# Four-layer graph network: layer 3's score columns beside the feature weights, two batches of six heads, and two reorderings

**Trace summary.** How to read it: one execution, slowest core, us unless ns; L and a number is a source line. 1 busy time by engine, 2 the same in 40 slices (tenths; PEclk the granted TensorE clock), 3 DMA queues, 4 the chain that set the end, 5 groups by cost and what they waited for, 6 DMA issues and landing times.

```text
span 448.6 us, 6606 instructions
## 1 busy us (share of the span) xinstructions
PE 427.1 (95%) x2539; PEld 373.6 (83%) x2539; DVE 334.1 (74%) x700; ACT 248.6 (55%) x372; POOL 11.2 (2%) x30
## 2 busy tenths in 40 slices
PE   8999999999999999999999998999979999989972
PEld 7888888889889889898899877878868888779962
DVE  6888798795885887977875565875598982654785
ACT  7864874745756647546585421244467753225930
POOL 1000000000000000000000001020000000010001
PEclk9999999999999999999999999999999999999985
DMA  8968758368276383482752052434447420000001
GB/s 293 349 237 255 251 192 296 110 212 249 68 248 209 105 270 118 159 259 80 256 210 72 26 159 73 133 106 140 164 156 241 143 72 0 1 1 1 0 2 70
DMA packets 25279, 67.15 MB, mean 150 GB/s; under 512 B 2144, under 2 KB 2208, under 8 KB 25248
## 3 DMA queue, kind: packets, MB, share of 16 engines
q1 hardware_dynamic: 25104, 66.71, 45.6%
q10 hardware_dynamic: 144, 0.02, 0.0%
HBM read 65.94 MB, written 0.79 MB: 149 GB/s over the span
## 4 chain that ended last, share of the span: by engine, by line
PE 83%; DVE 10%; ACT 3%; issue 2%; POOL 1%; POOLq 0%; DVEq 0%
PE heads_ps L1299 25%; PE acc_ps L1327 24%; PE heads_ps L1408 11%; PE acc_ps L1351 4%; PE acc_ps L1299 3%; PE misc_ps L1358 2%; PE misc_ps L1437 2%; PE misc_ps L1378 2%; DVE stats L926 1%; PE heads_ps L1444 1%; DVE w_lo L808 1%; PE acc_ps L1549 1%; PE heads_ps L1641 1%; DVE product L855 1%; DVE z L1027 1%
## 5 line engine op out<-in xcount | busy, mean ns | idle before, releaser
L808 DVE TENSOR_TENSOR w_lo<-w_raw,w_hi 128x2304 fp32r<-128x2304 f32 (+1 forms) x48 | 109.4, 2287 | 18.0 <-ACT w_hi L516 17.9
L516 ACT ACTIVATE w_hi<-w_raw 128x2304 fp32r<-128x2304 f32 (+1 forms) x48 | 91.3, 1909 | 17.7 <-PE heads_ps L1299 13.6
L1299 PE MATMUL heads_ps<-w_hi,xt_hi 128*128 128x512 f32 x216 | 63.5, 357 | 0.0
L1299 PE MATMUL heads_ps<-w_hi,xt_lo 128*128 128x512 f32 x216 | 62.1, 351 | 0.0
L1299 PE MATMUL heads_ps<-w_lo,xt_hi 128*128 128x512 f32 x216 | 61.6, 348 | 0.0
L1327 PE MATMUL acc_ps<-w_hi,z_hi 128*128 128x512 f32 x216 | 47.5, 341 | 1.7 <-ACT z_hi L585 1.7
L899 DVE SCALAR_TENSOR_TENSOR z<-heads_ps,bias_one,z 128x256 f32<-128x256 f32 x64 | 27.7, 478 | 25.8 <-ACT z L577 25.8
L1327 PE MATMUL acc_ps<-w_lo,z_hi 128*128 128x512 f32 x216 | 46.5, 337 | 0.0
L1327 PE MATMUL acc_ps<-w_hi,z_lo 128*128 128x512 f32 x216 | 46.4, 337 | 0.0
L572 ACT ACTIVATE z<-heads_ps,bias_neg 128x256 f32<-128x256 f32 x64 | 26.6, 467 | 26.4 <-PE heads_ps L1408 26.4
L1327 PEld LDWEIGHTS acc_ps<-w_lo,z_hi 128*128 128x128 f32 x216 | 36.8, 188 | 4.9
(11 more groups left out here) (196 smaller groups left out, 696.7 us busy)
## 6 DMA issues: line engine op xcount, KB each, us to landing
w_raw<-in_L_gnn_W SPq DMA_DIRECT2D x32, 1152.0 KB, 5.7
w_raw<-in_L_gnn_W SPq DMA_DIRECT2D x16, 768.0 KB, 4.7
homes<-in_L_gnn_a_src SPq DMA_DIRECT2D x9, 384.0 KB, 5.2
homes<-in_L_gnn_a_dst SPq DMA_DIRECT2D x9, 384.0 KB, 6.8
w_raw<-in_L_gnn_W SPq DMA_DIRECT2D x6, 384.0 KB, 6.2
xb<-in_L_gnn_b SPq DMA_DIRECT2D x6, 384.0 KB, 4.9
homes<-in_L_gnn_att_src SPq DMA_DIRECT2D x4, 256.0 KB, 4.3
homes<-in_L_gnn_att_dst SPq DMA_DIRECT2D x4, 256.0 KB, 5.4
```

What stands on the lines that cost most here:

```text
L516: act.activation(w_hi[:, u % SLOTS, 0:size], w_raw[:, u % RAWS, 0:size], ACT.Copy).then_inc(split_hi, 1)
L808: dve.tensor_tensor(w_lo[:, j, 0:size], w_raw[:, u % RAWS, 0:size], w_hi[:, j, 0:size].bitcast(F32), ALU.subtract).then_inc(split_lo, 1)
L1299: ins = pe.matmul(to[:, q:q + size], x_part[:, k, tile_k], w_part[:, o + q:o + q + size], start=opens and not (shared and t == 1 and n == ...
```

**Starting point.**

| what | value |
|---|---|
| time, median of 3 | 449.97 us (449.96 to 450.15) |
| the profiled execution's own time | 450.44 us |
| its span | 448.6 us |
| mean granted TensorE clock | 0.984 |
| TensorE matmuls busy | 427.1 us (95%) |
| VectorE busy | 334.1 us (74%) |
| ScalarE busy | 248.6 us (55%) |
| chain that ended last | PE 83%, DVE 10%, ACT 3%, issue 2% |

**Computes.**

```python
def _L3_gnn_ref(h, src, dst, W, attn_l, attn_r, W_res):
    hv = h.reshape(n, H, DIN)                       # n = 256, H = 12, DIN = 64
    ft = jnp.einsum('nhd,od->nho', hv, W)
    a1 = jnp.sum(ft * attn_l, axis=-1)
    a2 = jnp.sum(ft * attn_r, axis=-1)
    e = jax.nn.leaky_relu(a1[src] + a2[dst], negative_slope=NEG_SLOPE)
    m = jax.ops.segment_max(e, dst, num_segments=n)
    w = jnp.exp(e - m[dst])
    denom = jax.ops.segment_sum(w, dst, num_segments=n)
    alpha = w / jnp.maximum(denom[dst], 1e-16)
    agg = jax.ops.segment_sum(alpha[:, :, None] * ft[src], dst, num_segments=n)
    res = jnp.einsum('nhd,od->nho', hv, W_res)
    return jax.nn.relu((agg + res).reshape(n, H * DOUT))

# _gat_layer of layers 0 and 2, applied twice with an elu between:
    h = (x @ W).reshape(N, H, C)
    al_s = jnp.einsum('nhc,hc->nh', h, a_src)
    al_d = jnp.einsum('nhc,hc->nh', h, a_dst)
    e = jax.nn.leaky_relu(al_s[src] + al_d[dst], NEG_SLOPE)
    # softmax over the edges of one dst, then the weighted sum of h[src]
```

**Patch.** Layer 3: the score weights become four more columns of each block of w3 (132 columns, one copy of w3 per block), and the 12 separate score matmuls (6 for each tile) go; features and scores of half a tile are released together, copied by ScalarE, and VectorE then takes the scores. The heads are finished in two batches of six. Of the first batch only the inverse and the scaling stand ahead of the last two weights; its residual, addition and statistics come after. The last residual products go ahead of the aggregation of head 10. The statistics are taken over 384 columns at a time, and tile 0's variance comes before tile 1's addition. Small layer 3 tiles move into memory that was in use before.

Layer 2: the second head's scores are spread before the first head's aggregation, its Exp and count come before the first head's ELU, and its attention is turned inside the third head's product.

Start: 4 clearing matmuls instead of 16; 5 counting chunks, the first pair of blocks of x turned, 4 more chunks, the other two pairs; 5 chunks behind each block of the first product instead of 4.

```diff
-    EARLY, BETWEEN, PER_BLOCK = 7, 4, 4
-    LEAD = EARLY + 2 * BETWEEN
+    EARLY, LEAD, PER_BLOCK = 5, 9, 5
 
     behind = [range(LEAD + PER_BLOCK * k, min(LEAD + PER_BLOCK * (k + 1), EC)) for k in range(KD)]
 
     stepped = [c for c in range(LEAD) if c % 3 < 2]
-    for k, steps_here in enumerate((2, 3, 3, 3)):
+    for k, steps_here in enumerate((2, 3, 3, 3, 3)):
...
+        WIDE = P + 4
+        w3 = sb("w3", [P, KD, WIDE])
         w3res = sb("w3res", [P, P])
-        w3_att = sb("w3_att", [P, KD, 4])
...
-        WARM_START, WARM_SCORES, WARM_SOFTMAX, WARM_NORM = 16, 8, 13, 10
+        CLEARED, WARM_SCORES, WARM_SOFTMAX, WARM_NORM = 4, 8, 13, 10
...
+        def wide_ps(t, b):
+
+            return heads_ps[:, (2 * t + b) * BANK:(2 * t + b) * BANK + KU * WIDE].rearrange("p (k n) -> p k n", k=KU)
+
+
+        batches3 = [(0, HG), (HG, H3)]
+        late_ps = acc_ps[:, 0:2 * BANK].rearrange("p (t n) -> p t n", t=T)[:, :, 0:HG * C3]
...
             copy_attention(H0 + 1)
+            exps(H0 + 2)
             elu(L2, 0)
             high_half(u + 3)
-            exps(H0 + 2)
+            copy_attention(H0 + 2)
             copy_h(L2, 2, 0)
             high_half(u + 4)
             copy_h(L2, 2, 1)
             high_half(u + 5)
-            copy_attention(H0 + 2)
             high_half(u + 6)
...
-                act.wait_ge(ft3_done, t + 1)
-                act.activation(ft3[:, t, :, 0:C3], heads_ps[:, 2 * t * BANK:2 * t * BANK + D]
-                               .rearrange("p (h c) -> p h c", h=H3), ACT.Copy).then_inc(ft3_ready, 1)
+                for b in range(2):
+                    act.wait_ge(ft3_done, 2 * t + b + 1)
+                    act.activation(ft3[:, t, b * HG:(b + 1) * HG, 0:C3].rearrange("p (k c) n -> p k c n", c=2),
+                                   wide_ps(t, b)[:, :, 0:P].rearrange("p k (c n) -> p k c n", c=2), ACT.Copy)\
+                        .then_inc(ft3_ready, 1)
...
-                    dve.tensor_copy(w3[q, q], turned[q, NB:NB + C3])
+                    for k in range(KD):
+                        dve.tensor_copy(w3[q, k, q], turned[q, NB:NB + C3])
                     dve.tensor_copy(w3res[q, q], turned[q, NB + C3:NB + 2 * C3])
                     scored = w3_scores[q, :].rearrange("p (e k c) -> p k e c", e=2, c=2)
-                    ins = dve.tensor_copy(w3_att[q, :, c:c + 3:2], scored[:, :, :, c])
+                    ins = dve.tensor_copy(w3[q, :, P + c:P + c + 3:2], scored[:, :, :, c])
...
             softmax_max(H0 + 2, looped)
             low_half(u + 2)
-            elu_sum(L2, 0, 0)
-            elu_sum(L2, 0, 1)
-            z_low(L2, 0, 0)
-            z_low(L2, 0, 1)
+            head_count(L2, 1, looped)
+            elu(L2, 0)
             low_half(u + 3)
-            head_count(L2, 1, looped)
             scores(H0 + 3, C2, 0)
             scores(H0 + 3, C2, 1)
             low_half(u + 4)
...
-            dve.wait_ge(scored3, 1)
             for t in range(T):
-                ins = dve.tensor_copy(score3[:, t, :, :].rearrange("p e (k c) -> p e k c", c=2),
-                                      scored_ps[:, t, :, :].rearrange("p k (e c) -> p e k c", e=2))
+                for b in range(2):
+                    dve.wait_ge(ft3_ready, 2 * t + b + 1)
+                    ins = dve.tensor_copy(score3[:, t, :, b * HG:(b + 1) * HG].rearrange("p e (k c) -> p e k c", c=2),
+                                          wide_ps(t, b)[:, :, P:WIDE].rearrange("p k (e c) -> p e k c", e=2))
             ins.then_inc(score3_ready, 1)
...
-            def finish3(b):
-
+            def sums_of(b):
                 low, high = batches3[b]
-                hs, cols = slice(low, high), slice(low * C3, high * C3)
-                sums = sums_ps(low, high)
-                dve.wait_ge(agg3_done, high)
+                return slice(low, high), slice(low * C3, high * C3), sums_ps(low, high)
+
+            def invert3(b):
+
+                hs, _, sums = sums_of(b)
+                dve.wait_ge(agg3_done, hs.stop)
                 for t in range(T):
                     ins = dve.tensor_scalar(denom3[:, t, hs], sums[:, t, :, C3], ATT_EPS, None, ALU.max)
                 ins.then_inc(denom3_ready, 1)
                 dve.wait_ge(denom3_ready, b + 1)
                 dve.reciprocal(rdenom3[:, :, hs], denom3[:, :, hs]).then_inc(rdenom3_ready, 1)
+
+            def scale3(b, t):
+                hs, cols, sums = sums_of(b)
                 dve.wait_ge(rdenom3_ready, b + 1)
-                for t in range(T):
-                    inverse = rdenom3[:, t, hs].rearrange("p (h a) -> p h a", a=1).broadcast_to([P, high - low, C3])
-                    dve.tensor_tensor(y[:, t, cols].rearrange("p (h c) -> p h c", c=C3), sums[:, t, :, 0:C3], inverse,
-                                      ALU.mult).then_inc(scaled3, 1)
+                inverse = rdenom3[:, t, hs].rearrange("p (h a) -> p h a", a=1).broadcast_to([P, HG, C3])
+                dve.tensor_tensor(y[:, t, cols].rearrange("p (h c) -> p h c", c=C3), sums[:, t, :, 0:C3], inverse,
+                                  ALU.mult).then_inc(scaled3, 1)
+
+            def add3(b, t):
+
+                _, cols, _ = sums_of(b)
                 if b:
-                    dve.wait_ge(res3_done, T + b)
+                    dve.wait_ge(res3_done, T + 1)
                 else:
                     dve.wait_ge(res3_ready, T)
-                residual = late_ps[b - 1] if b else xb[:, :, cols]
-                for t in range(T):
-                    dve.wait_ge(scaled3, T * b + t + 1)
-                    dve.tensor_tensor(y[:, t, cols], y[:, t, cols], residual[:, t, :], ALU.add).then_inc(summed3, 1)
-                for t in range(T):
-                    dve.wait_ge(summed3, T * b + t + 1)
-                    dve.scalar_tensor_tensor(y[:, t, cols], y[:, t, cols], 0.0, x_nat[:, t, cols],
-                                             ALU.max, ALU.add).then_inc(added3, 1)
-                for t in range(T):
-                    dve.wait_ge(added3, T * b + t + 1)
-                    for j in range(low // 2, high // 2):
-                        moment_count[0] += 1
-                        dve.bn_stats(stats[:, t, j, :], y[:, t, j * P:(j + 1) * P]).then_inc(stats_ready, 1)
+                residual = late_ps if b else xb[:, :, cols]
+                dve.wait_ge(scaled3, T * b + t + 1)
+                dve.tensor_tensor(y[:, t, cols], y[:, t, cols], residual[:, t, :], ALU.add).then_inc(summed3, 1)
+                dve.wait_ge(summed3, T * b + t + 1)
+                dve.scalar_tensor_tensor(y[:, t, cols], y[:, t, cols], 0.0, x_nat[:, t, cols],
+                                         ALU.max, ALU.add).then_inc(added3, 1)
+                dve.wait_ge(added3, T * b + t + 1)
+                moment_count[0] += 1
+                dve.bn_stats(stats[:, t, b, :], y[:, t, cols]).then_inc(stats_ready, 1)
...
                 if p == 4:
-                    finish3(0)
-            finish3(1)
-            finish3(2)
+                    invert3(0)
+                    scale3(0, 0)
+                    scale3(0, 1)
+            add3(0, 0)
+            add3(0, 1)
+            invert3(1)
             for t in range(T):
+                scale3(1, t)
+            for t in range(T):
+                add3(1, t)
                 variance(3, t)
...
-            for n in range(WARM_START):
-                o = 3 * BANK + n % 4 * P
+            for n in range(CLEARED):
+                o = 3 * BANK + n * P
                 pe.matmul(heads_ps[:, o:o + P], zeros[:, :], zeros[:, :], start=True, stop=True)
             for c in range(EARLY):
                 count_chunk(c)
             pe.wait_ge(consts_ready, 1)
             pe.wait_ge(x_landed, 16)
-            for p in range(XP):
+            turn_pair(0)
+            for c in range(EARLY, LEAD):
+                count_chunk(c)
+            for p in range(1, XP):
                 turn_pair(p)
...
                 if (t, k) == (0, KD - 2):
                     turn_attention(L2, 0)
                 if (t, k) == (1, 0):
+                    spread_scores(H0 + 2)
                     aggregate(L2, 0)
-                if (t, k) == (1, 1):
-                    spread_scores(H0 + 2)
-            product_z(L2, 0, range(2))
-            turn_attention(L2, 1)
-            product_z(L2, 0, range(2, 4))
+                if (t, k) == (1, KD - 2):
+                    turn_attention(L2, 1)
+            product_z(L2, 0, range(4))
             spread_scores(H0 + 3)
             aggregate(L2, 1)
...
             for t in range(T):
                 pe.wait_ge(xt3_ready, t + 1)
                 for k in range(KD):
-                    ins = product3(scored_ps[:, t, k, :], t, k, w3_att[:, k, :])
-                if t == T - 1:
-                    ins.then_inc(scored3, 1)
-                else:
-                    for k in range(KD):
-                        ins = product3(heads_ps[:, k * P:(k + 1) * P], t, k, w3[:, :])
```

(75 more changed lines are left out.)

**After the run.** The kernel now needs 1.6% less time.

| | before | after |
|---|---|---|
| time, median of 4 | 450.06 us (449.96 to 450.79) | 442.93 us (442.66 to 443.26) |
| span of the profiled execution | 448.6 us | 441.0 us |
| mean granted TensorE clock | 0.984 | 0.992 |

The ratio of the times is 0.9839, with a 95% interval of 0.9821 to 0.9856: the change saves 7.1 us. The two profiled executions differ by 7.6 us.

The account below looks back on a forecast made before the run. TensorE was taken to bound the kernel up to layer 3, and chains across engines there and at both ends. Gains of 2.0 + 3.2 + 2.0 + 0.3 = 7.5 us gave 442.5 us, range 439.8 to 445.8.

Parts of the forecast that it names:

- The end of layer 3, forecast 3.2 us: Layer 3's tail: last weights go first, residual fills TensorE's wait, VectorE becomes the limit, one tile's variance sooner; gain 3.2 us.
- The head of layer 3, forecast 2.0 us: Layer 3's head: 24 narrow score matmuls go, ScalarE's first Prelu near 408.05 instead of 410.09; gain 2.0 us.
- Layer 2, forecast 2.0 us: Layer 2: moving VectorE's late softmax ahead of the ELU can take both waits, 2.7 us; counted as 2.0 us.
- The start, forecast a gain of 0.3 us: Start: four clearing matmuls remain of sixteen, but six counting chunks move into the product; net gain 0.3 us.
- the rival: First product: without clearing matmuls the clock stays at half, adding 12.7 us, ending near 455 us; chance of slower 0.03.

**Why the prediction was right.**

The forecast of 442.5 us (measured 442.93) held, and the main cause stands where it said: three chains across engines, in layer 2, at the head of layer 3 and at its end, that TensorE had waited on. In the traces they give 3.1, 1.7 and 3.2 us; the kernel as a whole went from 450.06 to 442.93 us (ratio 0.9839, 0.9821 to 0.9856). Each of the three gains also came with its part alone in the old kernel. That the sum came within 0.5 us is in part luck: in the traces the layer 2 term was 1.1 us too small, the terms of the start and of layer 3's head 0.85 and 0.3 us too large, and these errors nearly cancel.

**The end of layer 3, forecast 3.2 us: right by the trace, 2.5 us by the medians.** The forecast let the last weights go first, the late residual fill TensorE's wait, and VectorE become the limit. Before, VectorE finished six heads before it weighed the last two; TensorE waited 2.85 us, and its 28 last matmuls took 6.24 us. With only the new end put into the old kernel, the stretch from the first denominators to the last normalisation shrank from 16.14 to 12.90 us. Two things are in this. With the old order kept and TensorE's wait filled with 12 matmuls of zeros, the stretch took 14.06 us: in these executions 2.1 us were the halved pace. The other 1.2 us came from VectorE, which now works through the end without waiting, in wider pieces, and with tile 0's variance ready early. The forecast said that VectorE becomes the limit, and it did: TensorE ends at 430.09, VectorE inverts at 430.95. Its steps hold in size too: by the old times it had TensorE end near 434.6 and VectorE's statistics near 440.8, and with the new end alone they ended at 434.61 and 440.76. The clock's share is not constant: behind the same wait the old end took 14.06, 14.74, 15.36, 15.70 and 16.14 us in five traces. The longest is the one that the forecast was read from and is compared with here. By the medians the new end alone saved 2.5 us (450.18 to 447.69) and the filled wait alone 1.2 us (450.18 to 448.98), so that 3.2 us was hit this closely owes something to that execution.

**The head of layer 3, forecast 2.0 us: right in kind, 0.3 us too much.** The narrow score matmuls and the feature copy ahead of the first Prelu went; it came 1.74 us sooner relative to the turned x, and the loop of TensorE, ScalarE and VectorE carried that unchanged through 19 us (4.43 us ahead at the first Prelu, 4.41 at the first denominators). The forecast placed the Prelu 5.1 us after the start of the products; it came after 5.4. The products and the last half-tile copy ended as forecast, 3.4 us after the start. The mis-sized step lies behind them: from that copy to VectorE's first mask the forecast had 1.3 us and the trace has 1.55, of which the first spread, behind TensorE's 0.8 us wait, took 1.17 us in the chain where a spread took 0.89 us in the loop.

**Layer 2, forecast 2.0 us: undersized.** The two waits of 1.7 and 1.0 us were read rightly and both vanished, but 0.7 us were struck off for work behind them that might wait instead, and none did. With this part alone in the old kernel the stretch went from 21.13 to 18.00 us, by 3.1 us, more than the idle time itself. A wait also costs what TensorE loses around it. In the traces of the two kernels the stretch holds the same 98 matmuls, and TensorE is busy for 18.44 us with them before and for 17.99 after: 0.45 us for two interruptions, beside 2.69 us of idle time. The four transposes of an attention, for one, stand in the chain with 0.66 us behind the wait and with 0.44 us elsewhere.

**The start, forecast a gain of 0.3 us: wrong in sign in these two traces, and nothing by time.** The step that failed was the sum for the stretch: it added up TensorE's work (12 clearing matmuls less, 2.75 us; six chunks more in the product, 1.3 us; the other 1.1 us went, it seems, for a clock that might rise later), and TensorE's work does not set the next hand-over. The product does begin 1.85 us sooner. But the first attention's scores are spread 0.55 us later than before, with a new wait of 1.01 us in front. In all eight traces of this case this spread starts 10.0 us behind VectorE's first large low part (w_lo), with the old start too: VectorE makes two low parts, the counts and the scores one after another, and TensorE then takes the scores. That low part began at 25.03 before and at 25.56 after. In the kernel after, VectorE waits 1.78 us for a free one-hot buffer and then 0.78 us for ScalarE, which waits 2.12 us for a free buffer before two of the three step rows added to its queue and rounds the half matrix only behind them, at 23.41 instead of 20.99. With the start changed alone the kernel took 450.75 us where the kernel before took 450.29 (ratio 1.0013, 0.9982 to 1.0045). With VectorE making those step rows instead it took 449.94 us: the rounding began at 20.24, but VectorE, now with more rows to make, began its low part at 25.28, and the wait fell to 0.47 us. So ScalarE's queue accounts for about half of the wait and VectorE's own for the rest; the differences of the times themselves are within their scatter.

**The range and the rival.** The range of 439.8 to 445.8 us held the time with 3 us to spare on either side. The way to slower, a first product at half pace, did not come about: its 12 matmuls took 2.39 us in the first block, as before (2.37). Nor did the clock rise later: the clock's record in the two traces begins with the rise to full, at 7.34 us before and 7.36 after, with 16 clearing matmuls or with four. TensorE ran at half pace up to there in both; what changed is that x's first pair is now turned inside that stretch, with 0.87 us for four transposes in the chain instead of 0.44.

**What stays open.** The parts tried alone add up to more than the whole: 2.9, 3.1 and 2.5 us less and 0.5 more make 8.0, against 7.1. The score columns alone saved 3.1 us where the head accounts for 1.74. In that kernel's profiled execution the clock did not fall ahead of the last 28 matmuls (3.33 us for them), so its gain and the new end's are partly the same 2.1 us. Whether it stayed up in the other executions is not shown: five of the seven took 447.02 to 447.31 us, yet their mean granted clocks range from 0.987 to 0.992, and only one was profiled. Why it stayed up behind the same wait is open too.

**What to carry to other kernels.**

A wait of the engine that sets the time is worth its idle time plus what the interruption costs (here some 0.2 us each), if the work that ends it can be moved ahead of work that nobody is waiting for: look for the in-order queue in which the needed result stands last. Before moving work into a stretch, walk each engine's own queue through it, and ask which item behind the moved one is somebody's input; here an earlier first product gained nothing, since the next hand-over hung on VectorE's queue and on a rounding that stood behind three step rows on ScalarE. An engine that shows no wait can still be at the limit of another: look whether what it takes was ready only just then. Where a wait is followed by a fallen clock, fill it with useful work (here the late residual), and price the fall as a range.

**What the runs showed of the hardware.**

The same wait does not always end in the same clock. Five kernels with the old order had TensorE idle for 2.8 to 2.9 us before the same 28 matmuls. These took 6.24 us in the kernel before, 4.84 to 4.97 in three others and 3.33 with the score columns alone. The windows of the kernel before around that wait (stretch, length, busy time and instructions of PE, PEld, DVE, ACT and POOL, then granted clock, DMA share, GB/s):

```profile
424.00:431.40 7.40, 6.90 (x62) 6.43 (x60) 6.80 (x25) 6.08 (x16) 0.00 (x0) 1.00 0.01 3
431.40:434.27 2.87, 0.02 (x2) 0.00 (x1) 2.87 (x11) 0.00 (x0) 0.00 (x0) 0.95 0.00 0
434.27:440.60 6.33, 6.24 (x28) 6.04 (x28) 3.90 (x15) 0.00 (x0) 0.00 (x0) 0.50 0.00 0
```

The granted clock falls from 1.00 to 0.50 of full speed, from 2.4 to 1.2 GHz. It fell 0.3 us before the wait ended there. In the three others it fell 0.15, 0.5 and 1.6 us after the wait's end, with TensorE at work again, and in two of them it was back at 1.00 before the 28 matmuls were done; in the last it did not fall until they were over. The Trainium skill, in "TensorE: Matmul & The Clock Gate", Part 1, says that the chip looks at TensorE's activity in a free-running window and that how many matmuls run cold at the start of a kernel varies from run to run with its phase. These traces agree: at the start the clock rose at 7.34 to 9.23 us in the eight of them, and the spread behind the wait, from 3.33 to 6.24 us, is of the same kind.

The clock also fell once without an unusual wait. In the profiled execution with the start changed alone TensorE waited 0.8 us in all for the turned x of layer 3, as elsewhere, and 2.3 us after that wait the clock dropped, in a stretch where the other traces kept 1.00. The windows of that execution, in the same columns:

```profile
398.00:404.40 6.40, 5.58 (x39) 4.57 (x37) 3.40 (x7) 2.28 (x4) 1.83 (x4) 1.00 0.00 0
404.40:406.00 1.60, 1.60 (x10) 1.60 (x11) 0.00 (x0) 0.00 (x0) 0.00 (x0) 0.60 0.00 0
406.00:414.00 8.00, 8.00 (x40) 8.00 (x39) 1.20 (x7) 1.00 (x2) 0.00 (x0) 0.50 0.00 0
```

It stayed at 0.50 from 404.72 to 414.96 us, 10.2 us in which TensorE had no idle time. From the second turned tile to the first denominators that execution took 31.06 us where the kernel before took 26.80, and 454.43 us in all where most took 450 to 451. Some executions of the kernel before at 452 to 456 us may be the same: their mean granted clock was 0.973 to 0.983 where the others had 0.983 to 0.991. None of them was profiled.

In the first microseconds the granted clock of the profile reads 1.00 while TensorE runs at half pace: in the kernel after it reads 1.00 from 3.8 to 6.9 us, where ten counting matmuls took 2.29 us in the chain; ten of them took 1.11 us at 11.77. The clock's record in the trace has no entry before its first rise, at 7.36 us, and the column counts such time as full; so do the mean granted clocks. The Trainium skill says in the same page, Part 1, that clock events in a trace have been seen to be unreliable. Here those that are recorded agree with the durations, and only the stretch before the first one misleads; there the durations decide.
